# Output projection and o-expert products: native fp32 against three fp32r products of split operands

## The diff under test

The late weights (`lw_o`, `vT_o`, `mT_o`, `uT_o`) are split at the start of the attention block, the upper parts by ScalarE and the rests by GpSimd, ahead of the first GpSimd memsets; TensorE waits for the rests. ScalarE now writes `ctxT` rounded to fp32r, and a new VectorE step TC writes the rest, `ctxT_low`. VectorE's OV writes `xvo` and its rest in two operations. OUT and OV on TensorE each become three fp32r products for each native one, and wait for the rests.

```diff
     dve=(   # linear layer
-        ("SX", 0, 1), ("TN", 0, 0), ("OUT", -1, 3), ("QK", 1, 0), ("QK", 1, 1),
+        ("SX", 0, 1), ("TN", 0, 0), ("OUT", -1, 3), ("QK", 1, 0), ("QK", 1, 1), ("TC", 0, 0),
...
     dve=(   # mixture layer
-        ("SX", 0, 1), ("TN", 0, 0), ("OUT", -1, 3), ("M", 0, 2), ("QK", 1, 0), ("QK", 1, 1), ("MX", 0, 2),
+        ("SX", 0, 1), ("TN", 0, 0), ("OUT", -1, 3), ("M", 0, 2), ("TC", 0, 0), ("QK", 1, 0), ("QK", 1, 1), ("MX", 0, 2),
         ("OV", 0, 0), ("XT", 2),
...
+        late = {"lw_o": [128, KC, D], "vT_o": [128, KC, ER], "mT_o": [128, KC, D], "uT_o": [ER, D]}
+        out_w = {n: sb(f"{n}_upper", shape, F32R) for n, shape in late.items()}
+        out_low = {n: sb(f"{n}_lower", shape, F32R) for n, shape in late.items()}
...
                 def TC(g, s):   # TensorE
-                    fill("N", ctxT_ready, g, KC * s + KC - 1)
+                    fill("N", ctxT_split, g, s)
...
+                def three(x, x_low, w, w_low):
+                    return [(x_low, w), (x, w_low), (x, w)]
                 def OV(g, s):   # TensorE
-                    fill("N", xvo_ready, g, s)
-                    accumulate(psN[:, 0:T], *((k["vT_o"][:, kc], ctxT[:, kc]) for kc in range(KC))
-                               ).then_inc(ov_filled.sem, 1)
+                    fill("N", xvo_ready, g, 2 * s + 1)
+                    ctxT_split.wait(pe, g, s)
+                    products = []
+                    for kc in range(KC):
+                        products += three(out_w["vT_o"][:, kc], out_low["vT_o"][:, kc], ctxT[:, kc], ctxT_low[:, kc])
+                    accumulate(psN[:, 0:T], *products).then_inc(ov_filled.sem, 1)
                 def OUT(g, s):
-                    ctxT_ready.wait(pe, g, KC * s + KC - 1)
-                    w = k["mT_o" if mix else "lw_o"]
-                    products = [(ctxT[:, kc], w[:, kc]) for kc in range(KC)]
+                    ctxT_split.wait(pe, g, s)
+                    w = "mT_o" if mix else "lw_o"
+                    products = []
+                    for kc in range(KC):
+                        products += three(ctxT[:, kc], ctxT_low[:, kc], out_w[w][:, kc], out_low[w][:, kc])
                     if mix:
-                        xvo_ready.wait(pe, g, s)
-                        products.append((xvo[:], k["uT_o"][:]))
+                        xvo_ready.wait(pe, g, 2 * s + 1)
+                        products += three(xvo[:], xvo_low[:], out_w["uT_o"][:], out_low["uT_o"][:])
...
                 pe.wait_ge(init_pool, 4)
+                pe.wait_ge(late_lower, 4)
...
+                for n in late:   # ScalarE, ahead of its steps
+                    nc.scalar.activation(out_w[n][:], k[n][:], ACT.Copy).then_inc(late_upper, 1)
...
+                def TC(g, s):   # VectorE
+                    ctxT_ready.wait(dve, g, KC * s + KC - 1)
+                    if not is_mixture(g):
+                        nc.vector.tensor_tensor(ctxT_low[:].rearrange("p c t -> p (c t)"), psN[:, 0:KC * T],
+                                                ctxT[:].bitcast(F32).rearrange("p c t -> p (c t)"), ALU.subtract
+                                                ).then_inc(ctxT_split.sem, 1)
+                        return
+                    for kc in range(KC):
+                        ins = nc.vector.scalar_tensor_tensor(
+                            ctxT_low[:, kc], psN[:, kc * T:(kc + 1) * T], k["bias_v"][:, kc:kc + 1],
+                            ctxT[:, kc].bitcast(F32), ALU.add, ALU.subtract)
+                    ins.then_inc(ctxT_split.sem, 1)
                 def OV(g, s):   # VectorE
...
+                    xvo_ready.wait(dve, g, 2 * s)
+                    nc.vector.scalar_tensor_tensor(xvo_low[:], psN[:, 0:T], cT[:, 3, b:b + 1], xvo[:].bitcast(F32),
+                                                   ALU.mult, ALU.subtract).then_inc(xvo_ready.sem, 1)
...
+                for i, n in enumerate(late):   # GpSimd, ahead of its memsets
+                    pool.wait_ge(late_upper, i + 1)
+                    nc.gpsimd.tensor_tensor(out_low[n][:], k[n][:], out_w[n][:].bitcast(F32), ALU.subtract
+                                            ).then_inc(late_lower, 1)
                 nc.gpsimd.memset(minus1[:], -1.0).then_inc(init_pool, 1)
```

More of the change, by code:

```diff
@@ L778, in attention @@
         ctxt = sb("ctxt", [T, HEADS, HD])
-        ctxT = sb("ctxT", [128, KC, T])
+        ctxT = sb("ctxT", [128, KC, T], F32R)
+        ctxT_low = sb("ctxT_low", [128, KC, T], F32R)
         pooled = sb("pooled", [128, KC, G])
@@ L793, in attention @@
         xvs = [sb(f"xvs{n}", [128, GT]) for n in range(3)]
-        xvo = sb("xvo", [128, T])
+        xvo = sb("xvo", [128, T], F32R)
+        xvo_low = sb("xvo_low", [128, T], F32R)
         mrow = [sb(f"mrow{p}", [T, ROW_TILES, ROW_TILE]) for p in range(2)]
@@ L805, in attention @@
         w_upper, w_lower = sem("w_upper"), sem("w_lower")
+        late_upper, late_lower = sem("late_upper"), sem("late_lower")
         xt_filled, xnT_ready, low_ready = event("xt_filled", KC), event("xnT_ready", KC), event("low_ready", KC)
@@ L815, in attention @@
         tc_filled, ctxT_ready = event("tc_filled", G), event("ctxT_ready", KC * G)
+        ctxT_split = event("ctxT_split", G)
         out_filled, res_ready = event("out_filled", G), event("res_ready", G)
@@ L827, in attention @@
         xv_filled, xvs_ready = mixture_event("xv_filled", 3), mixture_event("xvs_ready", 3)
-        ov_filled, xvo_ready = mixture_event("ov_filled", G), mixture_event("xvo_ready", G)
+        ov_filled, xvo_ready = mixture_event("ov_filled", G), mixture_event("xvo_ready", 2 * G)
         m_filled, max_done = mixture_event("m_filled", 2 * G), mixture_event("max_done", 2 * G)
@@ L1242, in _ @@
                 dve.wait_ge(init_pool, 4)
-                run("dve", dict(LN=LN, QK=QK, SX=SX, M=M, MX=MX, XT=XT, G=G_, XV=XV, TN=TN, OV=OV, OUT=OUT),
+                run("dve", dict(LN=LN, QK=QK, SX=SX, M=M, MX=MX, XT=XT, G=G_, XV=XV, TN=TN, TC=TC, OV=OV, OUT=OUT),
                     {0: second_half})
```

## What the kernel has to compute

```python
h = concat([tok_embed(x), txt_embed(x_txt)], axis=1)          # 32 x 114 x 256
# layer 1, linear attention
q, k, v = fm(xn @ wq), fm(xn @ wk), xn @ wv                   # fm = elu + 1
h = h + (causal(q, k) @ v / den) @ wo
# layer 2, every projection p in q, k, v, o is an _svd_moe
def _svd_moe(x, Wm, U, S, V, b, idx, gates):
    main = einsum('bsd,od->bso', x, Wm)
    xvs = einsum('bsd,bkrd->bksr', x, V[idx]) * S[idx][:, :, None, :]
    expert = einsum('bkso,bk->bso', einsum('bksr,bkor->bkso', xvs, U[idx]), gates)
    return main + expert + b
ctx = softmax(q * HD**-0.5 @ k.T) @ v
h = h + _svd_moe(ctx, oWm, oU, oS, oV, ob, top_idx, gates)
```

## The kernel as it stood

| | before |
|---|---|
| time, median of 3 runs | 679.56 us (679.26 to 679.79) |
| profiled execution, its own time | 679.2 us |
| span of its profile | 677.4 us |
| TensorE matmul busy | 590.9 us (87%) |
| VectorE busy | 395.3 us (58%) |
| ScalarE busy | 244.9 us (36%) |
| GpSimd busy | 328.4 us (48%) |
| TensorE's share of the chain that ended last | 70% |
| TensorE busy from 150 to 420 us (linear layer) | 264.21 of 270 us |
| TensorE busy from 420 to 610 us (mixture layer) | 189.75 of 190 us |
| TensorE busy from 610 to 677 us (the end) | 48.16 of 67 us |

### One profiled run, no edit

One profiled execution on the slowest core, in us unless ns is written; L12 is line 12 of the kernel. 1 busy time (PEld: TensorE's weight loads), 2 busy tenths in 40 slices (PEclk: granted clock), 3 DMA queues, 4 the chain that ended last, 5 costly groups with the idle time before them and its releaser, 6 DMA issues.

```text
span 677.4 us, 14631 instructions
## 1 busy us (share of the span) xinstructions
PE 590.9 (87%) x6117; PEld 460.9 (68%) x6117; DVE 395.3 (58%) x866; ACT 244.9 (36%) x468; POOL 328.4 (48%) x329
## 2 busy tenths in 40 slices
PE   0897531699999999899999999999999999999782
PEld 0686330588888888676777878778787787877561
DVE  3478821488878887775564655546555465444531
ACT  1333630343343334432234344343443434333330
POOL 2785503675376337545464654646546365434000
PEclk9998755899999999999999999999999999999987
DMA  8930101000000000000000000000000000000000
GB/s 202 229 82 5 39 24 50 26 6 1 2 2 1 2 2 1 2 1 2 1 1 2 1 30 1 24 7 1 30 1 25 6 1 30 2 25 4 22 9 28
DMA packets 22442, 15.78 MB, mean 23 GB/s; under 512 B 12737, under 2 KB 21514, under 8 KB 22378
## 3 DMA queue, kind: packets, MB, share of 16 engines
q1 hardware_dynamic: 21624, 14.80, 8.5%
q0 software_dynamic: 736, 0.05, 0.2%
q10 hardware_dynamic: 18, 0.01, 0.0%
HBM read 9.89 MB, written 4.95 MB: 22 GB/s over the span
## 4 chain that ended last, share of the span: by engine, by line
PE 70%; DVE 7%; POOL 3%; ACT 1%; issue 1%; ACTq 0%; POOLq 0%; DVEq 0%
PE a_psA L884 27%; PE a_psS L937 13%; PE a_psO L884 9%; PE a_psO L1014 8%; PE a_psN L1025 4%; DVE a_probs L1153 3%; PE a_psN L1032 3%; POOL a_xn L1258 2%; PE a_psA L893 2%; PE a_psS L955 2%; PE a_psN L884 2%; DVE a_mrow L1161 1%; POOL a_q_half L1265 1%; PE a_psA L971 1%; DVE a_ctxt L1214 1%
## 5 line engine op out<-in xcount | busy, mean ns | idle before, releaser
L1265 POOL TENSOR_SCALAR a_q_half<-a_q_full,a_parity 128x456 f32<-128x456 f32 x64 | 94.0, 1481 | 55.9 <-ACT a_q_full L1072 55.9
L1258 POOL TENSOR_SCALAR a_xn<-hid,a_mv,a_rstd 114x256 f32<-114x256 f32 x64 | 80.6, 1270 | 2.8 <-POOL a_rstd L1252 2.7
L1153 DVE TENSOR_TENSOR a_probs<-a_psS,mask 114x912 f32<-114x912 f32 x64 | 67.9, 1102 | 21.4 <-PE a_psS L937 20.8
L1161 DVE TENSOR_REDUCE a_mrow<-a_psS 114x8 f32<-114x912 f32 x64 | 67.9, 1102 | 17.7 <-PE a_psS L937 17.7
L937 PE MATMUL a_psS<-a_q_half,a_k_full 32*114 32x228 f32 x1024 | 64.9, 369 | 3.6 <-POOL a_q_half L1265 3.6
L1265 POOL TENSOR_SCALAR a_k_half<-a_k_full,a_parity 128x456 f32<-128x456 f32 x32 | 45.2, 1425 | 44.0 <-ACT a_k_full L1072 44.0
L1014 PE MATMUL a_psO<-a_probs,v_ext 114*32 114x114 f32 x2048 | 64.0, 266 | 0.0
L1092 ACT ACTIVATE a_probs<-a_psS 114x912 f32<-114x912 f32 x64 | 56.1, 929 | 21.3 <-PE a_psS L937 21.3
L1106 ACT ACTIVATE a_avT<-a_psO 128x456 f32<-128x456 f32 x64 | 35.3, 551 | 61.7 <-PE a_psO L1014 61.7
L1252 POOL TENSOR_TENSOR a_rstd<-a_ve,lneps_half 114x4 f32<-114x4 f32 x16 | 16.6, 1038 | 82.7 <-DVE a_ve L1140 82.6
L1212 DVE RECIPROCAL a_rden<-a_psN 114x16 f32<-114x16 f32 x32 | 8.2, 256 | 82.2 <-PE a_psN L1025 82.2
(11 more groups left out here) (238 smaller groups left out, 1398.7 us busy)
## 6 DMA issues: line engine op xcount, KB each, us to landing
ximg<-in_x SPq DMA_DIRECT2D x6, 576.0 KB, 7.4
out<-hid SPq DMA_DIRECT2D x8, 308.0 KB
hid<-tok_scratch SPq DMA_DIRECT2D x2, 592.0 KB
out<-hid SPq DMA_DIRECT2D x8, 148.0 KB
tok_scratch<-y SPq DMA_DIRECT2D x2, 576.0 KB, 4.0
wraw<-in_L_tok_W_proj SPq DMA_DIRECT2D x3, 256.0 KB, 9.1
pos<-in_L_tok_pos_emb SPq DMA_DIRECT2D x1, 576.0 KB, 9.7
coef<-in_L_txt_coeff_weight,idx POOLq DMA_INDIRECT x22
```

What stands on the lines that cost most here:

```text
L1153: nc.vector.tensor_tensor(of_pair(probs[s % 2], p), pair(p), k["mask"][:].unsqueeze(1).unsqueeze(1).broadcast_to([T, 2, SLOTS, T]), ALU.mu ...
L1161: nc.vector.tensor_reduce(mrow[s % 2][:, 2 * p:2 * p + 2, 0:SLOTS], pair(p), AX.X, ALU.max).then_inc(max_done.sem, 1)
L1258: nc.gpsimd.tensor_scalar(xn[:, s], hid[:, sample(g, s)], mv[:, s, 0:1], rstd[:, s:s + 1], ALU.subtract, ALU.mult).then_inc(xn_ready.sem, 1)
L1265: ins = nc.gpsimd.tensor_scalar(half[tensor][g % 2][:, cc, par], full[tensor][g % 2][:, cc], parity[:, par:par + 1], None, ALU.mult)
```

## Timing with the edit

Change in run time: +2.9%.

The changed kernel takes 699.45 us (697.46 to 700.19), the kernel before 679.41 us beside it: a ratio of 1.0291, with a 95% interval from 1.0269 to 1.0313, so about 20 us slower. The profiled execution took 699.3 us, its span is 697.5 us.

The account below looks back on a forecast made before the run. TensorE was taken to bound the kernel where the change acts; 679.6 - 13.1 (projections and expert products) + 8 (first expert product) + 9.6 (wait for VectorE) + 4.5 (start) gave about 688 us, between 674 and 702.

Parts of the forecast that it names:

- The projection's gain: Output projections and expert products on TensorE: 0.16 us gained for each of 64 projections, 10.5 us, and 2.6 us for 32 expert products.
- TensorE's own gains count in full: TensorE is busy nearly all of 150 to 610 us, so what its own steps gain or lose counts in full.
- The loss in the first expert product: O-experts' first product: six fp32r products take 0.70 us against about 0.44 for four native records, about 8 us over 32.
- The wait for VectorE: VectorE writes the context's rest only after its reductions of M, holding TensorE's product 0.3 us in 32 samples, 9.6 us.
- The last samples: End of the mixture layer: no term of its own, the wait set at 0.3 us in each of 32 samples.
- The start: Start of the attention block: four weight rests precede GpSimd's memsets and delay the first transposes, about 4.5 us lost.

## Afterwards

### Why the prediction was right in direction and wrong in size

The change costs 20 us because three fp32r products for one native matmul save little on TensorE, while the split that they need puts VectorE in TensorE's way. The main cause is VectorE's new step that writes the rest of the context in the mixture layer: with this step left out and every product kept, the kernel took 687.0 us, a ratio to the kernel before of 1.0078 where the change has 1.0291, 14.5 of the 20 us.

- **The projection's gain, right for the mixture layer, too large for the linear one.** Forecast were 0.24 us for each of 32 mixture samples and 0.16 for each of 32 linear ones, 13 us. The mixture layer gave 0.23. The linear layer gave 0.26 us for a group of four samples, 0.06 each: a linear group takes 23.0 us instead of 23.3. The step that failed there is that TensorE's own gains count in full. In two of four samples TensorE only reached the next transposes earlier and waited there for VectorE's scaled context; this wait rose from 2.6 to 5.8 us in the whole trace. In one such sample VectorE was itself later, 2.50 us from the start of the transposes ahead to the scaled context instead of 1.69; whether its new step in the linear layer does that was not run. With the projection native again and all else kept, the kernel took 710.0 us, so it was worth about 9 us, not 13.
- **The loss in the first expert product, nearly right.** The forecast 0.26 us for each sample was measured as 0.24, from 0.54 to 0.78, in three of four samples; in the remaining one TensorE had waited behind this product before, and it went from 0.67 to 0.69. With this product native again the kernel took 693.9 us, a ratio 0.0101 lower, 6.9 us; 8 us had been forecast.
- **The wait for VectorE, right in mechanism, too small in size.** Forecast were 0.3 us in every sample, 9.6 us in all. In two samples of each group the product was held by 0.36 us more, in the third by 0.23; in the fourth the rest stood ahead of VectorE's scaled expert inputs, and the transpose of the maxima and the product behind these came 0.48 us later. Together that is 1.43 us a group; by the period of a group without the step (41.6 against 43.1 us) it is 1.47, or 11.8 us for eight groups.
- **The last samples, missed.** The forecast priced them like all others. Their stretch, about the last five samples of the mixture layer, took 45.0 us instead of 37.8, a loss of 7.1 where the same steps elsewhere lose 1.2 us in a group of four. With no next projection to fill the gaps, in the last two samples TensorE stood still for 1.40 us for the rest and in the last one for a further 0.89 us for the rest of the scaled expert product, where it had waited 0.69 and 0.52 us. And it ran these samples at a lower granted clock: 0.78 of full speed in this stretch, against 0.91 before. Of the two levels, 1.2 and 2.4 GHz, it was at the lower one more of the time; a score step, with the maxima subtracted, took 2.18 us then, and 1.17 at the higher level. With the rest left out the stretch takes 38.4 us at 0.91, so in these profiled runs nearly all of this loss hangs on the same step. How much of it is clock varies: with only the four weight rests moved off the start the same steps took 42.8 us, at 0.88. In the four profiled runs that kept the step the clock was 0.78 to 0.88 here, in both that left it out 0.91, as in the kernel before.
- **The start, right.** About 4.5 us were forecast for the four weight rests ahead of GpSimd's memsets. VectorE stood 4.53 us, and with the rests behind the first normalized inputs the kernel took 695.4 us, a ratio 0.0064 lower, 4.4 us. That the total agrees so well is in part luck: in that run's profile 4.1 us of the delay were regained at the third group of samples and only 2.7 us at the mixture layer, and the last samples happened to run at a higher clock.

The step that put the sum at 8 us instead of 20 is thus the term for VectorE's rest: 9.6 us were set down for it, and leaving it out gave 14.5. In the profiled runs without and with it, 9.4 us lie in the mixture layer up to the last samples (271.1 against 280.5 us) and 6.5 us in the last samples (38.4 against 45.0). The other step that failed is that the projection's gain counts in full: 13 us were set down, and about 9 measured, the linear layer giving about 2 of its 5.1. The four effects measured one by one come to 16.8 us; some 3 us of the 20 have no run of their own, and their cause stays open.

On the clock, here the windows of the last samples, in the kernel before, in the kernel after and in the one without the rest (columns: stretch, its length, TensorE busy and instructions, granted clock, DMA share, GB/s):

```profile
627.51:665.35 37.84, 29.13 (x344) 0.91 0.05 14
```

```profile
639.81:684.76 44.95, 33.81 (x368) 0.78 0.04 12
```

```profile
631.83:670.25 38.42, 28.92 (x368) 0.91 0.05 14
```

After and without the rest there are the same 368 instructions: with it, 4.9 us more busy time at the lower clock and 1.6 us more idle. The Trainium skill, page "TensorE: Matmul & The Clock Gate", section "What's actually happening", says that "the default state is throttled, and activity releases the throttle"; this trace agrees, with 0.78 where the engine waited more and 0.91 where it waited less. Idle time alone does not settle it: with only the weight rests moved TensorE stood idle for 11.8 us of these steps, against 11.1 us here, and the clock was 0.88.

The last projection of the kernel after shows both, wait and clock:

```profile
681.64 0.58 DVE L1244 SCALAR_TENSOR_TENSOR a_ctxT_low<-a_psN,bias_v,a_ctxT 128x114 fp32r<-128x114 f32 x2 [0.59 <-ACT a_ctxT L1133]
682.37 0.43 PE L891 MATMUL a_psN<-a_ctxT,a_vT_o_lower 128*128 128x114 f32 x1 [1.40 <-DVE a_ctxT_low L1244]
682.60 0.41 PE L891 MATMUL a_psN<-a_ctxT_low,a_vT_o_upper 128*128 128x114 f32 x1
...
684.28 0.34 DVE L1255 SCALAR_TENSOR_TENSOR a_xvo_low<-a_psN,a_cT,a_xvo 128x114 fp32r<-128x114 f32 x1
684.76 0.53 PE L891 MATMUL a_psO<-a_mT_o_upper,a_ctxT_low 128*114 128x256 f32 x1 [0.89 <-DVE a_xvo_low L1255]
```

The products now start over 0.2 us apart, against 0.11 us in the middle of the layer. TensorE stands idle for both of VectorE's new steps.

The linear layer's missing gain shows in TensorE's wait for `a_ctxt`, first before, then after; the other two lines are the waits for the rest of the context and, in the mixture layer, for the scaled expert inputs behind it (columns: engine, tile and line, what it waited for; us in total, times, longest):

```profile
PE a_psN L1032 <- DVE a_ctxt L1214: 2.6, 8, 1.1
```

```profile
PE a_psN L891 <- DVE a_ctxT_low L1244: 6.2, 19, 1.4
...
PE a_psN L1039 <- DVE a_ctxt L1233: 5.8, 12, 1.3
...
PE a_psA L978 <- DVE a_xvs L1217: 2.7, 7, 0.4
```

The sums of this view are less than the loss by the step that was measured, 14.5 us: a wait of TensorE is put down here only in part (0.20 us where the starts lie 0.36 us further apart). The distance between starts, and the run without the step, are the better measure.

### What to carry to other kernels

Price three fp32r products against one native matmul by the distance between starts: with 256 moving columns they saved 0.08 us for each native matmul, with 114 they lost 0.12 us (0.24 us for two), and the split of a moving operand that is made anew each time costs a step of another engine between producer and product. Look where that step falls in its engine's order, here behind 2.1 us of reductions on which TensorE waits next; a step of 0.57 us in each of 32 samples cost 14.5 us in all. And price the end of a kernel by itself: where no other work fills the gaps, an added hand-over is not hidden (here 1.40 us of waiting instead of 0.69), and TensorE's granted clock may be lower as well (here 0.78 to 0.88 with the step, 0.91 without).

### What the runs showed of the hardware

The records of native fp32 and of fp32r products with 114 moving columns and 128 columns of weights start the same 0.11 us apart; there are four native records and six of fp32r for the same result. The narrow fp32r product is thus hardly cheaper than one with 256 columns (0.12 us), though it streams less than half the columns. In the wide projection of the kernel before, the two native matmuls took 0.86 us to the start of the next step (245.87 to 246.73 us), and six fp32r products at 0.12 us each take 0.70 us. The Trainium skill, page "FP8 and Floating Point Precision", section "TensorE Precision Notes", counts four passes for true fp32; the wide projection agrees, 0.86 us for two native matmuls being 0.11 us for each of eight passes, so that by this count three products save at most a quarter. The narrow product saved nothing: six took 0.78 us to the next step where the native ones took 0.54.

On GpSimd the rest of a 128x512 weight took 1.27 us and that of a 128x256 one 0.73 us. On VectorE two rests of 128x114 took 0.57 us together and one alone 0.34 us, so the second cost 0.23 us beyond the first.
